# Who converts the rounded Gelu for the down product, and a normalisation moved ahead of two scans, in a one-core language-model tower

## The chip, the core and the metric

One core of a Trainium2 chip runs the whole kernel. Its engines are TensorE (PE in the profile, with its weight loads as PEld), VectorE (DVE), ScalarE (ACT), GpSimd (POOL) and SyncE (SP), which issues the transfers. The metric is the device time of one execution in microseconds, lower is better. The kernel before took 518.05 us, the median of three runs (517.4, 518.05 and 518.55). Times are given in us throughout; a time of day such as "at 259.45" counts from the start of the span.

## The reference

4 x 1024 token ids are turned into rows of 256 numbers by three small sine layers (`tok`), then pass a block with a gated scan and a gated product (`attn`), then a feed-forward block (`ffn`) with a Gelu made of 32 straight pieces and rounded to multiples of 1/256:

```
h = tok(ids)                                  # 3 sine layers, then a 64 -> 256 product
h = h + attn(layernorm(h))                    # second normalisation inside
h = h + ffn(layernorm(h))                     # "third normalisation" is this layernorm

attn: xn = rmsnorm(x);  g, v, d = xn@Wg+bg, xn@Wv+bv, xn@Wd+bd
      x  = x + scan(h_t = a_t*h_{t-1} + s_t),  s = sigmoid(g)*tanh(v),  a = 0.001+0.998*sigmoid(d)
      x  = x + (silu(xn@W_gate) * (xn@W_up)) @ W_out            # 256 -> 768 -> 256
ffn:  u  = round256(x@w1 + b1)                                  # 256 -> 1024
      u  = round256(interp(u, 33 breakpoints on [-4,4], exact gelu there))   # 0 below, u above
      out = round256(u@w2 + b2)                                 # 1024 -> 256
round256(x) = round(256*x)/256
```

## The kernel before

The 4096 tokens are worked in eight chunks of 512 (`NCH` = 8). Every engine runs its own program, and only semaphores join them. Each program is a `body(i, first, pair_)` that runs ten times, i = 0 to 9: passes 0, 1, 8 and 9 are written out, and passes 2 to 7 are three turns of a loop with an even and an odd pass in each. A pass works on three chunks at once: chunk i in its first part (embedding, gate/value/decay products, scan, second normalisation), chunk i-1 in its middle (gated product, third normalisation, feed-forward up product), chunk i-2 at its end (down product and output). So pass 1 has no down product yet, pass 8 has no scan any more, and pass 9 is only the last down product.

Within an engine the order is the order of the code. TensorE's pass is: embedding of chunk i (L447), six gate and up pairs with the output product behind them (L495, L511), the six gate/value/decay products (L482), half of the down product of chunk i-2 (`down`, L522), the transposes of the third normalisation's output (`to_columns`, L488), a quarter of `down`, then a wait for both parts of the transposed tile `xtb`, and then for both scans, the transposes of the scan (L622), and the eight up products of the feed-forward block (L495 on `xtb`), with the last quarter of `down` and the transposes for the next pass between them.

What VectorE does in the middle of a pass: it adds the output product onto the stream (L986), takes the statistics (L921, L926), from which GpSimd makes 1/sqrt(variance) with a power (L397, L399), multiplies gate and value (L1002, twice), runs the two scans (L1011, `for k in range(KD)`), and between the two it subtracts the mean and scales, the third normalisation (`third_norm`, L955, four instructions). In even passes a small copy of the scan's last column (L1020) follows. Then it writes the low part of `xtb` (`lo_parts`, L880), for which ScalarE has copied the high part (`hi_parts`, L671) after TensorE's transposes. GpSimd also makes the scans' decay (`decay`, L358, once for each half), the second one behind the power. A tile `X_hi` holds a value rounded for TensorE and `X_lo` the rest, so most products run three times.

The Gelu is done in four steps q = 0 to 3 of two blocks (1024 columns) each. ScalarE writes the up product as an int16 (L785), finds the segment (`segments`, L677) and takes the exact Gelu at both ends of it (`grid_values`, L685 and L686). VectorE takes the fraction and the difference and multiplies them (`slopes`, L886, L888, L891), then adds it to the lower end and rounds (`values`, L897, L900). L900 rounds by adding and subtracting one large number, and writes `ffn`, the stationary operand of `down`. The tables `GRID` (ScalarE) and `LATE` (VectorE) say behind which of the six gate and up pairs of the next pass the steps q = 2 and 3 come. In pass 8 all four steps are done at once, and the last down product (`last_down`, L536) takes them as they come.

Of the kernel before, what the change touches and what calls it, by code (L numbers as in the profile page):

```python
# [22 lines left out]
I32 = mybir.dt.int32  # L23
# [15 lines left out]
STEP = ROUND / QUANT  # L39
SEG = 64  # L40
# [10 lines left out]
GRID = ((2, 0), (2, 1)), ((3, 0),), ((3, 1),), (), (), (), ()  # L51


def tower(nc, ids, ids_rows, w_sine, w_emb, impulse, vectors, w_gvd, w_gu, w_out, f_w1, f_w2, f_b2,
# [12 lines left out]
    with ExitStack() as ctx:  # L67
# [574 lines left out]
        def _(act):  # L642
# [45 lines left out]

            def turns_of(n):

                layer, j = divmod(n, NPAIR)
                act.wait_ge(s_tok_mm, n + 1)
                nc.scalar.activation(turns[:, j], mmb[j][:], ACT.Identity, bias=bias_t[:, layer:layer + 1],
                                     scale=2 * TURNS if layer == 0 else TURNS).then_inc(s_tok_t, 1)
# [23 lines left out]
            def body(i, first, pair_):  # L718
# [15 lines left out]
                if active(first, 1):  # L734
# [3 lines left out]
                    for f in range(FS + 1):  # L738
# [11 lines left out]
                        if active(first, 2):  # L750
                            for q, step in GRID[f]:
                                (segments, grid_values)[step](i - 2, q)
# [8 lines left out]
                if active(first, 0):  # L761
                    wait(act, xs_rdy, i, 1)
                    wait(act, gvd_mm, i, NG, behind=1)
                    nc.scalar.activation(xsp[0][:], xs, ACT.Copy).then_inc(xs_hi[0], 1)
                if active(first, 0):
# [14 lines left out]
                for b in range(FF):  # L780
# [11 lines left out]
                    if active(first, 1) and (b == 2 or first == NCH and b in (4, 6)):  # L792
                        grid_values(i - 1, b // 2 - 1)
# [4 lines left out]
                if active(first, 1):  # L798
                    grid_values(i - 1, FP - 1 if first == NCH else 1)
# [5 lines left out]
        def _(dve):  # L805
# [76 lines left out]
            def slopes(c, q):  # L882
# [8 lines left out]
                V.tensor_tensor(g[:, 1], g[:, 1], num2[:, q], ALU.mult).then_inc(prod_rdy[0], 1)  # L891

            def values(c, q):
# [3 lines left out]
                V.scalar_tensor_tensor(out=g[:, 0], in0=g[:, 1], scalar=1.0 / SEG, in1=g[:, 0], op0=ALU.mult,  # L897
                                       op1=ALU.add).then_inc(interp_rdy[0], 1)
                wait(dve, interp_rdy, c, q + 1)
                V.tensor_scalar(ffn[:, 2 * q:2 * q + 2].rearrange("p b n -> p (b n)"), g[:, 0], STEP, STEP, ALU.add,  # L900
                                ALU.subtract).then_inc(ffn_rdy[0], 1)
# [27 lines left out]
            def body(i, first, pair_):  # L929
# [68 lines left out]
                if active(first, 0):  # L998
                    for k in range(KD):
# [4 lines left out]
                        if first == 0 and k == 0:  # L1004
                            split_lo(1, st_gu, wgu, 1)
                for k in range(KD):
# [5 lines left out]
                    if k == 0 and active(first, 1):  # L1012
                        third_norm(i - 1)
# [86 lines left out]
```

## Time and profile before

| | |
|---|---|
| median of three runs | 518.05 us |
| the profiled execution, its own time | 517.49 us |
| its span, first to last instruction | 515.7 us |
| PE busy | 482.7 us (94%) |
| PEld busy | 396.1 us (77%) |
| DVE busy | 397.2 us (77%) |
| ACT busy | 278.3 us (54%) |
| POOL busy | 120.9 us (23%) |
| chain that ended last, by engine | PE 77%, DVE 13%, ACT 6% |
| L900, x32 | 23.7 us busy, 740 ns each |
| period of a loop pass | 54.87 us |

Busy time is counted per engine, and the engines work beside each other, so the shares do not add up to one. The chain that ended last follows the work back from the last instruction, at each step to what released it. Matmuls are pipelined: the record of one overlaps the next, and from one start to the next is what it takes. The same holds on VectorE and ScalarE, where the next instruction begins 0.05 to 0.1 us before the end of the record ahead of it.

### The profile page before, as it was taken

The page shows a single profiled execution, that of the slowest core. Times are in us where ns is not written, and L with a number is a line of the kernel's source. Part 1 is how long each engine was busy: PE and PEld are TensorE (multiplying, and loading weights), DVE is VectorE, ACT ScalarE, POOL GpSimd, SP SyncE. Part 2 cuts the span into 40 slices and gives each one's busy share as a digit, 9 for nine tenths or more (in the row PEclk, how much of TensorE's full clock was granted, in tenths as well). Part 3 has the DMA queues.
Part 4 walks back from the last instruction along what each step waited for, and adds up shares of the span by engine and source line. Part 5 has one row for each costly group of instructions (what it writes and reads, how often), then busy time and mean ns, then how long its engine had stood idle before and what let it go on. Part 6 is the DMA issues. An engine that isn't in the chain of part 4 may idle for free.

```text
span 515.7 us, 6982 instructions
## 1 busy us (share of the span) xinstructions
PE 482.7 (94%) x2356; PEld 396.1 (77%) x2356; DVE 397.2 (77%) x647; ACT 278.3 (54%) x436; POOL 120.9 (23%) x150
## 2 busy tenths in 40 slices
PE   7867999889999999999999999999999999999954
PEld 4325678568898888888897889888988888789844
DVE  5845664668996899689977998789968996896595
ACT  4876412498147933685348714891478335930580
POOL 1041630221522062205121332205220621000000
PEclk8875999999999999999999999999999999999996
DMA  8600000000001000100001000100010001000101
GB/s 250 210 1 1 0 0 1 0 2 1 0 2 42 0 2 0 42 1 0 0 0 41 0 0 0 41 0 0 0 41 0 0 0 37 4 1 2 41 0 41
DMA packets 7855, 10.34 MB, mean 20 GB/s; under 512 B 733, under 2 KB 6942, under 8 KB 7838
## 3 DMA queue, kind: packets, MB, share of 16 engines
q1 hardware_dynamic: 7838, 10.12, 6.0%
q8 instruction: 9, 0.15, 0.1%
q14 instruction: 8, 0.07, 0.0%
HBM read 5.93 MB, written 4.19 MB: 20 GB/s over the span
## 4 chain that ended last, share of the span: by engine, by line
PE 77%; DVE 13%; ACT 6%; issue 1%; DMA 1%; POOL 0%; POOLq 0%; SPq 0%; DVEq 0%; ACTq 0%
PE bank L495 37%; PE bank L511 16%; PE bank L522 9%; PE bank L482 6%; PE bank L488 3%; PE bank L622 2%; PE bank L447 2%; DVE wf_lo L874 1%; DVE arena L891 1%; DVE arena L897 1%; DVE arena L888 1%; DVE arena L916 1%; DVE bank L910 1%; DVE arena L831 1%; PE bank L467 1%
## 5 line engine op out<-in xcount | busy, mean ns | idle before, releaser
L511 PE MATMUL bank<-wout,sw 128*128 128x256 f32 x384 | 88.1, 379 | 0.0
L495 PE MATMUL bank<-xt_a_hi,wgu_hi 128*128 128x512 f32 x192 | 81.3, 423 | 4.2 <-DVE xt_a_lo L880 1.8
L511 PEld LDWEIGHTS bank<-wout,sw 128*128 128x128 f32 x384 | 72.2, 190 | 10.3
L495 PE MATMUL bank<-xt_a_hi,wgu_lo 128*128 128x512 f32 x192 | 75.6, 394 | 0.0
L495 PE MATMUL bank<-xt_a_lo,wgu_hi 128*128 128x512 f32 x192 | 75.5, 393 | 0.0
L743 ACT ACTIVATE arena<-bank 128x512 f32<-128x512 f32 x48 | 28.4, 593 | 79.3 <-PE bank L495 78.9
L888 DVE TENSOR_TENSOR arena<-arena 128x1024 f32<-128x1024 f32 x32 | 44.0, 1374 | 22.3 <-ACT arena L686 22.3
L785 ACT ACTIVATE arena<-bank,vecs 128x512 int16<-128x512 f32 x64 | 42.6, 679 | 33.0 <-PE bank L495 33.0
L522 PE MATMUL bank<-wf_hi,ffn 128*128 128x256 f32 x224 | 54.5, 283 | 0.0
L522 PE MATMUL bank<-wf_lo,ffn 128*128 128x256 f32 x224 | 53.6, 279 | 0.0
L495 PE MATMUL bank<-xt_b_hi,wf_hi 128*128 128x512 f32 x128 | 52.5, 410 | 0.7
L495 PE MATMUL bank<-xt_b_hi,wf_lo 128*128 128x512 f32 x128 | 50.6, 395 | 0.0
L495 PE MATMUL bank<-xt_b_lo,wf_hi 128*128 128x512 f32 x128 | 50.6, 395 | 0.0
L770 ACT ACTIVATE arena<-bank,vecs 128x512 f32<-128x512 f32 x48 | 32.7, 688 | 26.3 <-PE bank L482 26.3
L495 PEld LDWEIGHTS bank<-xt_a_hi,wgu_hi 128*128 128x128 f32 x192 | 36.5, 190 | 13.0 <-issue 3.9
L495 PEld LDWEIGHTS bank<-xt_a_lo,wgu_hi 128*128 128x128 f32 x192 | 36.5, 190 | 7.9
L522 PEld LDWEIGHTS bank<-wf_lo,ffn 128*128 128x128 f32 x224 | 42.1, 188 | 0.5
L522 PEld LDWEIGHTS bank<-wf_hi,ffn 128*128 128x128 f32 x224 | 42.0, 188 | 0.5
L495 PEld LDWEIGHTS bank<-xt_a_hi,wgu_lo 128*128 128x128 f32 x192 | 36.4, 190 | 7.2
L965 DVE SCALAR_TENSOR_TENSOR arena<-arena,bank 128x512 f32<-128x512 f32 x48 | 32.5, 676 | 11.9 <-ACT arena L743 11.9
L891 DVE TENSOR_TENSOR arena<-arena 128x1024 f32<-128x1024 f32 x32 | 39.3, 1229 | 1.1
L897 DVE SCALAR_TENSOR_TENSOR arena<-arena 128x1024 f32<-128x1024 f32 x32 | 39.0, 1220 | 0.4
(118 smaller groups left out, 905.9 us busy)
## 6 DMA issues: line engine op xcount, KB each, us to landing
out<-arena SPq DMA_DIRECT2D x7, 512.0 KB, 2.9
arena<-f_w SPq DMA_DIRECT2D x2, 1024.0 KB, 13.0
arena<-w_gu SPq DMA_DIRECT2D x1, 1536.0 KB, 8.4
arena<-w_gvd SPq DMA_DIRECT2D x1, 768.0 KB, 5.0
arena<-w_out SPq DMA_DIRECT2D x1, 768.0 KB, 10.1
out<-arena SPq DMA_DIRECT2D x2, 256.0 KB, 2.1
arena<-ids SPq DMA_DIRECT2D x2, 128.0 KB, 3.6
arena<-w_sine SPq DMA_DIRECT2D x1, 192.0 KB, 3.8
```

The lines of the kernel that those rows point to most:

```text
L482: mm = pe.matmul(dst, lhs, rhs, start=n == 0, stop=n == len(terms) - 1)
L488: mm = pe.transpose(trb[k][:, t * P:(t + 1) * P], src[:, t, k * P:(k + 1) * P], ident[:])
L495: mm = pe.matmul(dst, lhs, rhs, start=n == 0, stop=n == len(terms) - 1)
L511: mm = pe.matmul(dst, sw[:, a, rows_], wout[0][:, f, :], start=f == 0 and t % 2 == 0, stop=f == FS - 1 and t % 2 == 1, skip_group_check=True)
L522: mm = pe.matmul(mmb[use % 4][:, t % 2 * D:(t % 2 + 1) * D], ffn[:, b, t * P:(t + 1) * P], wf2[e][:, b, :], start=b == 0 and e == 0, stop= ...
L743: nc.scalar.activation(th[:, f % 2], mmb[(GU0 + 2 * f) % 4][:], ACT.Tanh, scale=0.5).then_inc(th_rdy[0], 1)
L770: nc.scalar.activation(gvd[:, g, k], mmb[(GVD0 + n) % 4][:], ACT.Tanh, bias=gvd_b[:, g, k:k + 1], scale=1.0 if g == 1 else 0.5).then_inc(g ...
L785: nc.scalar.activation(num[:, b], src, ACT.Identity, bias=f1_b[:, b:b + 1]).then_inc(num_rdy[0], 1)
L888: V.tensor_tensor(g[:, 1], g[:, 1], g[:, 0], ALU.subtract).then_inc(diff_rdy[0], 1)
L891: V.tensor_tensor(g[:, 1], g[:, 1], num2[:, q], ALU.mult).then_inc(prod_rdy[0], 1)
L897: V.scalar_tensor_tensor(out=g[:, 0], in0=g[:, 1], scalar=1.0 / SEG, in1=g[:, 0], op0=ALU.mult, op1=ALU.add).then_inc(interp_rdy[0], 1)
L965: V.scalar_tensor_tensor(out=th[:, f % 2], in0=th[:, f % 2], scalar=1.0, in1=gate, op0=ALU.add, op1=ALU.mult).then_inc(sg_rdy[0], 1)
```

## The change

The rounding now comes from a write as int32. The product of `slopes` is scaled by 256/64 as well, `values` adds 256 times the lower end and writes the sum as int32 into the grid tile, and L900 is gone from VectorE. ScalarE has a new function `ffn_values`, which reads the int32, multiplies by 1/256 and writes `ffn`; it is called four times a pass, and the table `GRID` is laid out anew for it. The third normalisation now stands in front of both scans instead of between them.

```
-GRID = ((2, 0), (2, 1)), ((3, 0),), ((3, 1),), (), (), (), ()
+GRID = ((0, 2), (2, 0)), ((2, 1),), ((3, 0), (1, 2), (3, 1)), (), ((2, 2),), (), ()
...
+            def ffn_values(c, q):
+
+                wait(act, interp_rdy, c, q + 1)
+                nc.scalar.activation(ffn[:, 2 * q:2 * q + 2].rearrange("p b n -> p (b n)"),
+                                     grid[:, q % RG, 0].bitcast(I32), ACT.Copy, scale=1.0 / QUANT).then_inc(ffn_rdy[0], 1)
...
                             for q, step in GRID[f]:
-                                (segments, grid_values)[step](i - 2, q)
+                                (segments, grid_values, ffn_values)[step](i - 2, q)
...
+                if active(first, 2) and first <= NCH:
+                    ffn_values(i - 2, FP - 1)
...
                     if active(first, 1) and (b == 2 or first == NCH and b in (4, 6)):
+                        if b == FF - 2:
+                            ffn_values(i - 1, 0)
                         grid_values(i - 1, b // 2 - 1)
...
                 if active(first, 1):
-                    grid_values(i - 1, FP - 1 if first == NCH else 1)
+                    if first == NCH:
+                        ffn_values(i - 1, 1)
+                        grid_values(i - 1, FP - 1)
+                        for q in range(2, FP):
+                            ffn_values(i - 1, q)
+                    else:
+                        grid_values(i - 1, 1)
...
-                V.tensor_tensor(g[:, 1], g[:, 1], num2[:, q], ALU.mult).then_inc(prod_rdy[0], 1)
+                V.scalar_tensor_tensor(out=g[:, 1], in0=g[:, 1], scalar=QUANT / SEG, in1=num2[:, q], op0=ALU.mult,
+                                       op1=ALU.mult).then_inc(prod_rdy[0], 1)
...
-                V.scalar_tensor_tensor(out=g[:, 0], in0=g[:, 1], scalar=1.0 / SEG, in1=g[:, 0], op0=ALU.mult,
+                V.scalar_tensor_tensor(out=g[:, 0].bitcast(I32), in0=g[:, 0], scalar=QUANT, in1=g[:, 1], op0=ALU.mult,
                                        op1=ALU.add).then_inc(interp_rdy[0], 1)
-                wait(dve, interp_rdy, c, q + 1)
-                V.tensor_scalar(ffn[:, 2 * q:2 * q + 2].rearrange("p b n -> p (b n)"), g[:, 0], STEP, STEP, ALU.add,
-                                ALU.subtract).then_inc(ffn_rdy[0], 1)
...
+                if active(first, 1):
+                    third_norm(i - 1)
                 for k in range(KD):
...
-                    if k == 0 and active(first, 1):
-                        third_norm(i - 1)
```

VectorE in the even pass of the loop, before: the two products of gate and value (L1002), a scan (L1011), the third normalisation (L955), the other scan, the copy of the last column, and the low part of `xtb` (L880). Rows named ISA or REGISTER_ALU prepare a wait.

```order
L1002 SCALAR_TENSOR_TENSOR arena<-arena 128x512
L240 ISA
L1011 SCALAR_TENSOR_TENSOR arena<-arena 128x512
L955 TENSOR_SCALAR arena<-arena,mv,rstd 128x256 x4
L240 REGISTER_ALU
L1011 SCALAR_TENSOR_TENSOR arena<-arena 128x512
L1020 COPY carry<-arena 128x2
L240 REGISTER_ALU
L880 TENSOR_TENSOR xt_b_lo<-bank,xt_b_hi 128x512 x2
```

The same place in the changed kernel, where L1015 is the product, L968 the normalisation, L1026 the scan, L1033 the copy and L895 the low part:

```order
L1015 SCALAR_TENSOR_TENSOR arena<-arena 128x512
L968 TENSOR_SCALAR arena<-arena,mv,rstd 128x256 x4
L239 ISA
L1026 SCALAR_TENSOR_TENSOR arena<-arena 128x512
L239 REGISTER_ALU
L1026 SCALAR_TENSOR_TENSOR arena<-arena 128x512
L1033 COPY carry<-arena 128x2
L239 REGISTER_ALU
L895 TENSOR_TENSOR xt_b_lo<-bank,xt_b_hi 128x512 x2
```

The normalisation has moved over the first scan; nothing stands any longer between the last gate and value product and the normalisation's wait for GpSimd's power.

ScalarE at the end of pass 8, before: the last int16 writes (L785), the last segment (L677) and the Gelu pairs (L685, L686) of q = 2 and q = 3.

```order
L785 ACTIVATE arena<-bank,vecs 128x512
L685 ACTIVATE arena<-arena 128x1024
L686 ACTIVATE arena<-arena,quarter 128x1024
L785 ACTIVATE arena<-bank,vecs 128x512
L677 ACTIVATE arena<-arena,floor_t 128x1024
L685 ACTIVATE arena<-arena 128x1024
L686 ACTIVATE arena<-arena,quarter 128x1024
```

And in the changed kernel, where L792 is the int16 write, L676 the segment, L684 and L685 the Gelu pair, and L691 the new conversion:

```order
L792 ACTIVATE arena<-bank,vecs 128x512
L691 ACTIVATE ffn<-arena 128x1024
L684 ACTIVATE arena<-arena 128x1024
L685 ACTIVATE arena<-arena,quarter 128x1024
L792 ACTIVATE arena<-bank,vecs 128x512
L676 ACTIVATE arena<-arena,floor_t 128x1024
L691 ACTIVATE ffn<-arena 128x1024
L684 ACTIVATE arena<-arena 128x1024
L685 ACTIVATE arena<-arena,quarter 128x1024
L691 ACTIVATE ffn<-arena 128x1024 x2
```

Two conversions stand in front of the last Gelu pair, one of them before the pair of q = 2, and two behind it.

## Rows read from the trace of the kernel before

**Rows 1.** Busy time by engine, even pass 4 (columns PE, PEld, DVE, ACT, POOL, clock)
```profile
216.46:271.33 54.87, 54.75 (x286) 47.00 (x286) 45.90 (x76) 31.30 (x51) 14.93 (x17) 1.00 0.03 10
```

**Rows 2.** Timeline of VectorE, even pass 4 (start us, us, engine, line)
```profile
257.11 1.29 DVE L1002 SCALAR_TENSOR_TENSOR arena<-arena 128x512 f32<-128x512 f32 x2
258.32 1.22 DVE L1011 TENSOR_TENSOR_SCAN arena<-arena 128x512 f32<-128x512 f32 x1
259.45 1.63 DVE L955 TENSOR_SCALAR arena<-arena,mv,rstd 128x256 f32<-128x256 f32 x4
261.00 1.21 DVE L1011 TENSOR_TENSOR_SCAN arena<-arena 128x512 f32<-128x512 f32 x1
...
262.51 1.29 DVE L880 TENSOR_TENSOR xt_b_lo<-bank,xt_b_hi 128x512 fp32r<-128x512 f32 x2
```

**Rows 3.** Timeline of TensorE's weight loads, pass 4, at the scan's transposes
```profile
263.77 0.19 PEld L522 LDWEIGHTS bank<-wf_lo,ffn 128*128 128x128 f32 x1
...
264.03 0.86 PEld L622 LDWEIGHTS bank<-ident,arena 128*128 128x128 f32 x8
```

**Rows 4.** Timeline of GpSimd, even pass 4
```profile
257.35 0.47 POOL L397 TENSOR_SCALAR pin<-mv 128x4 f32<-128x4 f32 x1 [0.25 <-DVE mv L926]
257.90 1.36 POOL L399 TENSOR_TENSOR rstd<-pin,expo 128x4 f32<-128x4 f32 x1
259.35 0.63 POOL L358 TENSOR_SCALAR arena<-arena 128x512 f32<-128x512 f32 x1
```

**Rows 5.** Timelines of VectorE and GpSimd, odd pass 3
```profile
206.17 1.28 DVE L1011 TENSOR_TENSOR_SCAN arena<-arena,carry 128x512 f32<-128x512 f32 x1
207.64 1.29 DVE L880 TENSOR_TENSOR xt_b_lo<-bank,xt_b_hi 128x512 fp32r<-128x512 f32 x2 [0.19 <-ACT xt_b_hi L671]
...
202.90 1.49 POOL L399 TENSOR_TENSOR rstd<-pin,expo 128x4 f32<-128x4 f32 x1
```

**Rows 6.** Timeline of pass 8, the same work with no scan near
```profile
475.70 0.20 POOL L397 TENSOR_SCALAR pin<-mv 128x4 f32<-128x4 f32 x1 [36.15 <-DVE mv L926]
...
475.98 1.02 POOL L399 TENSOR_TENSOR rstd<-pin,expo 128x4 f32<-128x4 f32 x1
...
477.04 1.38 DVE L955 TENSOR_SCALAR arena<-arena,mv,rstd 128x256 f32<-128x256 f32 x4 [1.49 <-POOL rstd L399]
```

**Rows 7.** Timelines of VectorE, GpSimd and TensorE, pass 1 and its end
```profile
96.68 1.29 DVE L880 TENSOR_TENSOR xt_b_lo<-bank,xt_b_hi 128x512 fp32r<-128x512 f32 x2 [0.15 <-ACT xt_b_hi L671]
...
113.02 1.28 DVE L880 TENSOR_TENSOR xt_a_lo<-bank,xt_a_hi 128x512 fp32r<-128x512 f32 x2
...
91.80 1.49 POOL L399 TENSOR_TENSOR rstd<-pin,expo 128x4 f32<-128x4 f32 x1
...
114.70 0.59 PE L495 MATMUL bank<-xt_a_hi,wgu_hi 128*128 128x512 f32 x1 [1.75 <-DVE xt_a_lo L880]
```

**Rows 8.** Groups by line (busy us, mean ns of one, idle before)
```profile
L897 DVE SCALAR_TENSOR_TENSOR arena<-arena 128x1024 f32<-128x1024 f32 x32 | 39.0, 1220 | 0.4
...
L685 ACT ACTIVATE arena<-arena 128x1024 f32<-128x1024 int16 x32 | 33.8, 1055 | 0.6
...
L900 DVE TENSOR_SCALAR ffn<-arena 128x1024 fp32r<-128x1024 f32 x32 | 23.7, 740 | 1.1
```

**Rows 9.** Timelines of the end of pass 8 and of pass 9
```profile
502.91 1.22 DVE L888 TENSOR_TENSOR arena<-arena 128x1024 f32<-128x1024 f32 x1
...
499.15 1.06 ACT L685 ACTIVATE arena<-arena 128x1024 f32<-128x1024 int16 x1
500.12 1.13 ACT L686 ACTIVATE arena<-arena,quarter 128x1024 f32<-128x1024 int16 x1
...
507.43 0.58 PE L536 MATMUL bank<-wf_hi,ffn 128*128 128x256 f32 x1 [2.02 <-DVE ffn L900]
```

**Rows 10.** Windows where TensorE stood or had just stood (clock after POOL)
```profile
114.70:116.00 1.30, 1.30 (x4) 1.01 (x5) 0.35 (x1) 0.92 (x1) 0.00 (x0) 0.60 0.06 13
...
444.00:445.20 1.20, 0.12 (x2) 0.04 (x1) 1.20 (x3) 1.06 (x2) 0.00 (x0) 1.00 0.00 0
```

More of the change, by code:

```diff
@@ L38 @@
 QUANT = 256.0
-STEP = ROUND / QUANT
 SEG = 64
```

## The prediction, made before the changed kernel ran

> **What bounds the kernel now.** I read the page first (TensorE busy 94% of the span), then the busy time by stretch. In a loop pass TensorE is busy 54.75 of 54.87 us at full clock [rows 1], while VectorE is busy 45.90 and ScalarE 31.30. So in passes 2 to 7 time taken off VectorE is worth nothing by itself; only what makes TensorE wait counts. Next I read the timelines for the points where TensorE takes something from VectorE, looking for the one with the least room. It is the low part of `xtb`, L880: in pass 4 it runs from 262.51 to 263.80 [rows 2], and TensorE's weight loads, 0.12 apart in the down product, go from 263.77 to 264.03 there [rows 3]. That hand-over has 0 to 0.17 us of room: none if the gap of 0.26 is already a wait for L880, 0.17 if a hand-over takes 0.06 and the rest is the sequencer passing three waits. I take 0.1. Outside the loop VectorE and ScalarE are on the path in two places: at the end of pass 1, where TensorE stands 1.75 us for the low part of `xta` [rows 7], and in passes 8 and 9, where the last step of the Gelu sets when the last down product begins [rows 9].
>
> **The change part by part.**
>
> *L900 goes.* 32 instructions of 740 ns, 23.7 us of VectorE [rows 8]. Its place ahead of the next instruction is 0.61 us from start to start. In the loop this is covered by TensorE, which is full; what is late next is the hand-over above, and L900's absence does not reach it, since the stage before it starts from TensorE's output product, and the second L1002 waits for ScalarE's fifth gate/value/decay output. At the end of pass 1 and in pass 8 it counts (below).
>
> *The multiply and the add of `slopes` and `values`.* Both are now the form of L897, 1220 ns [rows 8], as before within 10 ns. The int32 write I take as free; to be dearer it would have to run at less than one element a step, and nothing in the rows says so. Bounds: 0 to 0.05 us for each of the two on the path at the end.
>
> *The conversion on ScalarE.* Such a Copy of 1024 columns from int32 is not in the trace. The nearest are L685, 1055 ns [rows 8], and L686 with a bias, 1.13 us [rows 9]; from start to start a Gelu takes 0.97 [rows 9]. I take 0.95 as its place and 1.05 as its length, with bounds of 0.9 and 1.15. In the loop four of them make 3.8 us, on an engine idle for 23.6 of 54.87 us. Queued behind the first three are the Tanh of pairs 1 to 3, of which only that of pair 3 comes later than before, by about 2 us, while its consumer on VectorE has the Gelu of q = 2 to do first. The fourth waits for the add of q = 3 and stands ahead of the six gate/value/decay outputs; that add is done before TensorE has the first of them. I cost all this at nothing.
>
> *The third normalisation moves over the first scan.* This is the main term. It needs GpSimd's power, which ends at 257.90 + 1.36 = 259.26 [rows 4]. Before, VectorE filled that time with a scan (258.32 to 259.45) and then found the power done. Now VectorE stands from 258.32 until it is there, and both scans come behind the normalisation. Nothing is won on TensorE for it: the transposes L488 follow the down product without a wait. What is queued behind the standing VectorE is both scans, the copy and L880, so all of them come later. Even pass, by start-to-start times of [rows 2]: normalisation at 259.20 (0.1 taken off for a power that runs partly alone, 0.04 added for the hand-over), first scan 1.55 later at 260.75, second scan 1.13 later at 261.88, L880 1.51 later at 263.39, against 262.51 before. That is 0.88 late; less 0.1 of room, TensorE stands 0.78 us longer. Odd pass: the power ends at 202.90 + 1.49 = 204.39 [rows 5], normalisation at 204.33, scans at 205.88 and 207.07 (1.28 less the overlap of 0.09 is 1.19 each), L880 at 208.26 against 207.64, 0.62 late, 0.52 with the room off. Three of each: 3 x (0.78 + 0.52) = 3.9 us. The stand does not shrink later in the pass, because everything behind L622 on TensorE moves with it.
> Bounds: the power may run in 1.02 as in pass 8 [rows 6], starting where it does now, which takes 0.3 and 0.4 off; then the loop costs 3 x (0.5 + 0.2) = 2.1. At the other end the power is not shortened and there is no room: 3 x (0.98 + 0.72) = 5.1.
>
> In [rows 4] and [rows 6] the power takes 1.36 beside products and a scan and 1.02 alone, and L955 takes 1.63 beside the decay and 1.38 alone. The Trainium skill, GPSIMD Engine Reference, Specifications, says that GpSimd shares its SBUF interfaces with VectorE and contends with VectorE instructions that have two SBUF inputs or run in a two-port mode. By that rule the scan, which reads two tiles, slowed the power, and with it gone perhaps two thirds of the extra 0.34 to 0.47 go: the normalisation would start about 0.15 earlier than I take, and the loop would cost 3.0 rather than 3.9.
>
> *Pass 1.* The power ends at 93.29 [rows 7], so the normalisation starts at 93.3, the scans at 94.85 and 96.04, then the small scaling of b2 and L880 at about 97.6 against 96.68: TensorE's L622 comes 0.9 later, and the rest of the pass with it. Then L900 is missing in front of the low part of `xta` (start 113.02 [rows 7]), which gives back 0.6 to 0.7. Sum +0.2, between 0 and +0.5.
>
> *Passes 8 and 9.* Before, VectorE set the pace here: its last difference L888 began at 502.91 though the Gelu pair was there at 501.25 [rows 9], and TensorE began on the last step at 507.43. Now each step costs VectorE 0.7 us less and ScalarE 0.95 more, and ScalarE sets the pace. Two conversions stand ahead of the last pair, which ends at 501.25 + 1.9 less 0.13 (the pair waited that long for its segment before) = 503.02. Then difference, multiply and add take 1.25 + 1.26 + 1.22 = 3.74 with hand-over, until 506.8, and a conversion of 1.05 follows, until 507.91, TensorE 507.97. Against 507.43 that is +0.55, between +0.4 and +0.8. The conversion is now on the path, and longer than L900 was.
>
> *The sum.* 3.9 + 0.2 + 0.55 = 4.65. The profiled execution took 517.49 (1.8 us of it around the span), so 522.1 by its own time. The median of the runs is 0.56 above it, which would make 522.7; I say 522.4.
>
> **The rivals.**
>
> *A. Not slower: the power and the normalisation run at their lone prices.* With VectorE standing, L397 could take 0.20, the power 1.02 and L955 1.30 from start to start [rows 6]. Then the normalisation starts at 257.18 + 0.28 + 1.02 + 0.08 = 258.56, L880 at 258.56 + 1.30 + 1.13 + 1.51 = 262.50, just when it did. It decides at that point: a normalisation before 258.6 in an even pass costs the loop nothing, and the sum is +0.75, 518.2 to 518.8. Against it: the two gate and value products still run beside L397 and the start of the power, and the decay still begins 0.09 after the power, beside the normalisation [rows 4].
>
> *B. The clock at the loop's entry.* After the 1.75 us stand TensorE's clock is at 0.60 and then 0.50 of full [rows 7, 10], its 1.2 GHz level; eight matmuls there come 0.43 apart instead of 0.23, 1.6 us. I expect that stand to be 1.1 to 1.2 us. In [rows 10] a stand of 1.1 us at 444.0 left the clock at 1.00. If it stays up, the sum is 4.65 - 1.6, 520.5. Against it: pass 1 now has a new stand of about 1 us ahead of L622. With A as well, the change would be faster: 517.0.
>
> *C. The clock in the loop.* The new stands of 0.5 to 0.8 us could pull the clock down each time: 1.6 x 6 more, 532. The row at 444.0 speaks against it.
>
> *D. ScalarE late.* If the int32 Copy took twice what I say, the fourth conversion would end about 1.2 us after the time of the first gate/value/decay output; the six outputs catch up 0.1 each, so the second scan's decay would be about 0.6 late in every pass, and the end 2 us: 528. Rows of the same size at 1.05 and 1.13 speak against it.
>
> **How the numbers follow.** Forecast 0.68, with its own range 520.5 to 524.3 from the bounds above (2.1 + 0 + 0.4 to 5.1 + 0.5 + 0.8). A alone 0.10, B alone 0.09, A with B 0.05, C 0.04, D 0.04. The range of 8 in 10 reaches to A below and stops short of C and D above: 518.5 to 524.8. About 0.2% (1 us) is what a measurement of this kernel tells from no change. Faster: A with B, and part of A, 0.08. Same: most of A, and what is left of B with the low bounds, 0.12. Slower: the rest, 0.80.
>
> **What would show it.** In the timeline of VectorE the normalisation should be preceded by a stand of 0.7 to 1.0 us released by GpSimd's power, and L895 should begin 0.5 to 1.0 us later against the first weight load of the down product. Busy time by stretch should show loop passes of 55.4 to 55.7 us, with TensorE's busy time still near 54.75; even passes should lose more than odd ones. A new wait of TensorE's L621 or its weight load for `xt_b_lo` should carry nearly all of it. ScalarE should show 32 conversions near 1.05 us. In pass 8 the last difference should wait for ScalarE. A loop pass still at 54.9 would prove the main term wrong, and then A; a mean conversion beyond 1.2 us would point to D.

## The result, and where the time went

| | before | changed |
|---|---|---|
| median | 518.05 us (516.65 to 518.77, 5 runs) | 520.75 us (520.18 to 522.63, 5 runs) |
| profiled execution, its own time and span | 517.49 and 515.7 us | 520.18 and 518.4 us |
| DVE busy / ACT busy | 397.2 / 278.3 us | 377.5 / 309.4 us |
| PE busy | 482.7 us | 481.9 us |

The changed kernel is slower: the ratio to the kernel before is 1.0066, with an interval of 1.0041 to 1.0091. I had forecast 522.4 us, so the time lies 1.65 us below the forecast and inside the range. VectorE was relieved of 20 us and the kernel still lost time.

The loop passes lost more than I forecast. Busy time by stretch of the changed kernel, passes 3 to 5 (columns as in [rows 1]):

```profile
160.80:216.51 55.71, 54.88 (x286) 47.00 (x286) 43.39 (x71) 35.06 (x55) 14.76 (x17) 1.00 0.03 10
216.51:272.35 55.84, 54.89 (x286) 47.00 (x286) 43.48 (x72) 35.31 (x55) 14.65 (x17) 1.00 0.03 10
272.35:328.08 55.73, 54.89 (x286) 46.99 (x287) 43.58 (x71) 35.07 (x55) 14.70 (x17) 1.00 0.03 9
```

Against 54.87 in [rows 1] a pass takes 0.84 (odd) to 0.97 (even) more, while its TensorE work is the same within 0.15. The waits of the changed kernel name the place (engine, what waits, for what: us in total, times, longest):

```profile
DVE arena L968 <- POOL rstd L398: 7.8, 8, 1.5
...
PE bank L621 <- DVE xt_b_lo L895: 5.8, 7, 1.1
```

And the timeline of even pass 4 shows the chain, VectorE with GpSimd and TensorE's weight loads (start, us, engine, line; in square brackets the idle time before and what ended it); it answers to [rows 2 to 4]:

```profile
256.84 1.62 DVE L1015 SCALAR_TENSOR_TENSOR arena<-arena 128x512 f32<-128x512 f32 x2
257.24 0.50 POOL L396 TENSOR_SCALAR pin<-mv 128x4 f32<-128x4 f32 x1
...
257.83 1.49 POOL L398 TENSOR_TENSOR rstd<-pin,expo 128x4 f32<-128x4 f32 x1
...
259.35 1.79 DVE L968 TENSOR_SCALAR arena<-arena,mv,rstd 128x256 f32<-128x256 f32 x4 [0.90 <-POOL rstd L398]
259.40 0.63 POOL L357 TENSOR_SCALAR arena<-arena 128x512 f32<-128x512 f32 x1
...
261.06 2.33 DVE L1026 TENSOR_TENSOR_SCAN arena<-arena 128x512 f32<-128x512 f32 x2
...
263.52 1.29 DVE L895 TENSOR_TENSOR xt_b_lo<-bank,xt_b_hi 128x512 fp32r<-128x512 f32 x2
...
263.82 0.19 PEld L521 LDWEIGHTS bank<-wf_lo,ffn 128*128 128x128 f32 x1
265.05 0.86 PEld L621 LDWEIGHTS bank<-ident,arena 128*128 128x128 f32 x8 [1.04 <-issue]
```

VectorE stands 0.90 us for the power; L895 ends at 264.81 and the weight load comes at 265.05, 0.24 later. Before, L880 ended at 263.80 and the load came at 264.03, 0.23 later [rows 2, 3]. The hand-over is the same, so I read it as TensorE already waiting for this tile before the change, with no room; experiment 4 tests that. From the last down load to L621 the gap grew from 0.26 to 1.23.

The whole difference between the two profiled executions, from mark to mark (a mark is the start of one instruction in both; each row is the time from the mark of the row above):

| stretch | before | changed | difference | what it holds |
|---|---|---|---|---|
| start to the scan's transposes, pass 1 | 98.07 | 98.80 | +0.73 | +1.03 wait at L621, -0.3 already there before any edited line (the ids' transfer, 3.3 against 3.6 us) |
| to the first gate product of pass 2 | 16.63 | 15.75 | -0.88 | low part of `xta` no longer behind L900 |
| to the seventh triple of up products, pass 2 | 46.88 | 46.25 | -0.63 | +0.9 wait at L621, -1.55 clock |
| passes 3 to 7 | 274.35 | 278.83 | +4.48 | five waits at L621 |
| to the first gate product of pass 8 | 9.26 | 8.49 | -0.77 | the same place as above, at the loop's exit |
| to the first int16 write of pass 8 | 37.70 | 37.82 | +0.12 | |
| to the last step of the last down product | 24.54 | 25.41 | +0.87 | the conversions |
| to the first output add of that step | 2.96 | 1.72 | -1.24 | clock |

These make 2.68, against 2.7 between the spans. A triple of up products is the three products of one block, and this mark also parts the passes below. Sorted: seven waits at L621 +6.4, the tail +1.0, the two places where L900 had stood before `xta` -1.65, the transfer -0.3, TensorE's clock -2.8.

The clock rows. In the kernel before TensorE's clock went to 0.60 at the loop's entry [rows 10]; in the changed kernel it stayed up there (1.00, the 2.4 GHz level), and it was down earlier, and up again, at the very end:

```profile
114.55:116.00 1.45, 1.45 (x6) 1.23 (x7) 0.09 (x1) 1.45 (x2) 0.00 (x0) 1.00 0.04 11
500.00:507.00 7.00, 4.96 (x26) 4.66 (x25) 4.75 (x6) 6.88 (x8) 0.00 (x0) 0.55 0.00 0
507.00:511.35 4.35, 2.75 (x22) 2.55 (x20) 3.14 (x3) 1.44 (x2) 0.00 (x0) 0.95 0.00 0
511.35:513.00 1.65, 1.65 (x14) 1.65 (x15) 0.00 (x0) 0.00 (x0) 0.00 (x0) 1.00 0.00 0
```

The same end of the kernel before, whose last step began at 507.43:

```profile
507.43:509.50 2.07, 2.07 (x9) 2.07 (x10) 0.00 (x0) 0.00 (x0) 0.00 (x0) 0.50 0.00 0
```

The end of pass 8 in the changed kernel, ScalarE and VectorE and TensorE's last step:

```profile
503.21 1.04 ACT L691 ACTIVATE ffn<-arena 128x1024 fp32r<-128x1024 int32 x1
...
504.34 1.06 ACT L684 ACTIVATE arena<-arena 128x1024 f32<-128x1024 int16 x1
...
505.30 1.13 ACT L685 ACTIVATE arena<-arena,quarter 128x1024 f32<-128x1024 int16 x1
...
506.47 1.23 DVE L903 TENSOR_TENSOR arena<-arena 128x1024 f32<-128x1024 f32 x1 [0.81 <-ACT arena L685]
...
508.99 1.22 DVE L913 SCALAR_TENSOR_TENSOR arena<-arena 128x1024 int32<-128x1024 f32 x1
510.25 1.06 ACT L691 ACTIVATE ffn<-arena 128x1024 fp32r<-128x1024 int32 x1 [2.86 <-DVE arena L913]
...
511.35 0.39 PE L535 MATMUL bank<-wf_hi,ffn 128*128 128x256 f32 x1 [1.60 <-ACT ffn L691]
```

The last difference now waits for ScalarE, and the conversion stands between the last add and TensorE. The conversion ahead of the Gelu pair occupies ScalarE for 1.13 us (503.21 to 504.34).

### The profile page after: what moved, and what is told of

It is laid out like the page before. It is cut to its first block, busy times and chain, and to the rows that moved or that the text cites. A ratio compares the mean times of both kernels' runs of the same rounds, so it can differ in the third digit from the quotient of the medians.

```text
span 518.4 us, 6988 instructions
## 1 busy us (share of the span) xinstructions
PE 481.9 (93%) x2356; PEld 394.9 (76%) x2356; DVE 377.5 (73%) x615; ACT 309.4 (60%) x468; POOL 119.8 (23%) x150
## 4 chain that ended last, share of the span: by engine, by line
PE 66%; DVE 14%; ACT 10%; issue 4%; POOL 4%; DMA 1%; POOLq 0%; DVEq 0%; SPq 0%; ACTq 0%
PE bank L494 37%; PE bank L510 16%; PE bank L481 4%; DVE arena L1026 3%; PE bank L521 3%; POOL rstd L398 2%; PE bank L621 2%; DVE arena L968 2%; PE bank L446 2%; ACT arena L792 2%; PE bank L487 1%; ACT arena L777 1%; DVE xt_b_lo L895 1%; DVE wf_lo L889 1%; DVE arena L929 1%
## 5 line engine op out<-in xcount | busy, mean ns | idle before, releaser
L792 ACT ACTIVATE arena<-bank,vecs 128x512 int16<-128x512 f32 x64 | 42.7, 679 | 39.5 <-PE bank L494 39.5
L903 DVE TENSOR_TENSOR arena<-arena 128x1024 f32<-128x1024 f32 x32 | 44.0, 1374 | 29.8 <-ACT arena L685 29.8
L691 ACT ACTIVATE ffn<-arena 128x1024 fp32r<-128x1024 int32 x32 | 34.0, 1061 | 18.0 <-DVE arena L913 17.7
```

The costliest lines, as they stand in the source:

```text
L691: nc.scalar.activation(ffn[:, 2 * q:2 * q + 2].rearrange("p b n -> p (b n)"), grid[:, q % RG, 0].bitcast(I32), ACT.Copy, scale=1.0 / QUANT ...
L792: nc.scalar.activation(num[:, b], src, ACT.Identity, bias=f1_b[:, b:b + 1]).then_inc(num_rdy[0], 1)
L903: V.tensor_tensor(g[:, 1], g[:, 1], g[:, 0], ALU.subtract).then_inc(diff_rdy[0], 1)
```

## Experiments

Two questions: which edit costs what, and what sets the size of each cost. The theory after the comparison was: the moved normalisation costs 0.9 a pass because TensorE had no room at L621, and the conversion gains at the two `xta` places and loses in the tail. The rivals were that the conversion on ScalarE, not the normalisation, delays the loop, and that a good part of the difference is TensorE's clock.

**1. The normalisation's move alone**, on the kernel before.

```
+                if active(first, 1):
+                    third_norm(i - 1)
                 for k in range(KD):
...
-                    if k == 0 and active(first, 1):
-                        third_norm(i - 1)
```

> The kernel before with the third normalisation in front of both scans and nothing else. Theory S (VectorE stands for GpSimd's power, and the scans and the low part of xtb come later): loop passes of 55.7 to 55.9 us instead of 54.87, +5.4 over passes 2 to 7, and +1.0 in pass 1, with no L900 taken away to give it back; about +6.4 us at TensorE's first up product of pass 8, 4.8 if the clock stays up at the loop's entry. Theory C (the new conversions on ScalarE are what lengthens the passes): passes stay at 54.9 and the time within 0.5 us of before.

Measured: 521.73 us (519.7 to 522.59, 6 runs), ratio 1.0086 (1.0061 to 1.0112); the first up product of pass 8 came at 485.81 against 481.29, 4.5 us later. Passes 3 to 7 take 55.72 and 55.84 in turn, as in the changed kernel, and so do the waits:

```profile
DVE arena L955 <- POOL rstd L399: 7.8, 8, 1.5
...
PE bank L622 <- DVE xt_b_lo L880: 5.8, 7, 1.1
```

So the loop's loss is all the normalisation's. The lower of the two sums, 4.8, in which the clock stays up, was the nearer one. TensorE stood 1.63 at the loop's entry, hardly less than the 1.75 of [rows 7], and yet its clock stayed up. The timeline, and the busy time there (columns as in [rows 1]):

```profile
115.41 0.49 PE L495 MATMUL bank<-xt_a_hi,wgu_hi 128*128 128x512 f32 x1 [1.63 <-DVE xt_a_lo L880]
```

```profile
114.00:116.00 2.00, 0.59 (x3) 0.51 (x4) 1.50 (x3) 2.00 (x3) 0.00 (x0) 1.00 0.00 0
```

**2. The conversion alone**: the changed kernel with the normalisation back between the scans.

> The changed kernel with the third normalisation back between the scans: the int32 write and ScalarE's conversion alone. Theory S: loop passes back at 54.9 us, VectorE stands nowhere for the power; pass 1 0.6 shorter; the last down step begins 0.9 us later against the start of the feed-forward product in pass 8 than before. Sum +0.3 by waits; with the clock up at the loop's entry (1.5 us) and in the last down step (1.2 us), -2.4, so 515.5 to 518.5. Theory C: passes of 55.7 us or more and a time of 521 or more.

Measured: 515.12 us (513.11 to 517.42, 12 runs), ratio 0.9959 (0.994 to 0.9979). This half of the change makes the kernel faster. The time is below the 515.5 to 518.5 that I expected; what that sum lacked is the 0.76 at the loop's exit, and it had 0.6 for the 0.88 in pass 1. Its passes take 54.87, no L621 waits for VectorE's low part, and mark by mark it has the changed kernel's other differences: first gate product of pass 8 0.76 earlier after the loop, last step 0.88 later after the first int16 write. The rival that ScalarE's conversions delay the loop falls. The 0.76 also belongs to L900: the stand there is 1.08 in experiment 1, which keeps L900, and 0.36 here. The two profiled executions, changed and this one, lie 6.5 apart at the last output (513.07 against 506.55), seven waits of 0.93.

**3. The normalisation moved further**, in front of the gate and value products as well, on the changed kernel. If the products slow the power, it must now run at its lone price.

```
+                if active(first, 1):
+                    third_norm(i - 1)
                 if active(first, 0):
                     for k in range(KD):
                         wait(dve, gvd_th, i, 3 * k + 2)
...
-                if active(first, 1):
-                    third_norm(i - 1)
                 for k in range(KD):
```

> The changed kernel with the third normalisation moved once more, in front of the two gate and value products as well, so that VectorE does nothing at all beside the power. If the products were what slows GpSimd, L397 takes 0.20 and the power 1.02 instead of 0.50 and 1.49. If both are only slow in this place for GpSimd's own reasons, they stay at 0.50 and 1.49. Whichever it is, the products then come behind the normalisation, so the passes should be no shorter than 55.6.

Measured in one run: 524.85 us, passes of 56.12 and 56.25. Even pass 4:

```profile
259.20 0.20 POOL L396 TENSOR_SCALAR pin<-mv 128x4 f32<-128x4 f32 x1
...
259.48 1.01 POOL L398 TENSOR_TENSOR rstd<-pin,expo 128x4 f32<-128x4 f32 x1
...
260.52 1.79 DVE L968 TENSOR_SCALAR arena<-arena,mv,rstd 128x256 f32<-128x256 f32 x4 [1.64 <-POOL rstd L398]
```

The power is back at 1.01, the price of pass 8 [rows 6]. What had slowed it is therefore VectorE's gate and value product, not the scan. The other kernels say the same. Beside a scan and beside nothing it takes the same time: 1.49 in experiment 2, where the scan runs behind the product, and 1.49 in the changed kernel, where VectorE stands; 1.36 and 1.34 in the kernel before [rows 4] and in experiment 1. And the excess over 1.01 goes by how long the product runs beside it: 0.50 us (257.90 to 258.40 in [rows 2, 4]) with 0.35 of excess, 0.63 in the changed kernel and 0.62 in experiment 2 with 0.48 each, about 0.47 in experiment 1 with 0.33, none here with none.

**4. Is there any room at L621?** The kernel before with one small statistics instruction put in front of the low part of `xtb`.

```
                 if active(first, 1):
+                    V.bn_stats(emb_st[:], wemb[0:HB, :])
                     lo_parts(i - 1, t4_hi, xtb, t4_lo)
```

> The kernel before with one more statistics instruction (65x256, about 0.35 us from start to start, its result not used) in front of the low part of xtb in every pass that has one. It measures the room of that hand-over. With no room on TensorE's side, only VectorE's own idle in front of L880 covers it (0.05 even, 0.2 to 0.3 odd): even passes +0.3, odd +0.1. With 0.17 us of room on TensorE's side: even +0.13, odd +0.

Measured: 518.41 us (517.69 to 519.78, 10 runs), ratio 1.0028 (1.0009 to 1.0046). The instruction slid into a gap that VectorE had there, so it delayed the low part by only 0.15 in even and 0.05 in odd passes, less than I wanted. But each pass grew by just that, 55.01 and 54.91 against 54.87. A delay of 0.05 passes through: the room is nothing. The instruction is on the kernel before, so L900 is still there. Of the stand at the loop's entry it shows something else: 1.61 us, shorter than experiment 1's, and yet the clock fell.

```profile
114.95 0.49 PE L495 MATMUL bank<-xt_a_hi,wgu_hi 128*128 128x512 f32 x1 [1.61 <-DVE xt_a_lo L880]
```

```profile
116.00:117.00 1.00, 1.00 (x4) 0.81 (x3) 0.94 (x1) 0.02 (x1) 0.00 (x0) 0.50 0.00 0
```

**5. Pass 8's conversions on VectorE**, all four, read from int32; based on experiment 2.

```
+            def converted(c, q):
+                wait(dve, interp_rdy, c, q + 1)
+                V.tensor_scalar(ffn[:, 2 * q:2 * q + 2].rearrange("p b n -> p (b n)"), grid[:, q % RG, 0].bitcast(I32),
+                                1.0 / QUANT, None, ALU.mult).then_inc(ffn_rdy[0], 1)
```

> The conversion alone (normalisation between the scans) with the four conversions of pass 8 back on VectorE, as a multiply from int32 by 1/256. It isolates what ScalarE's conversions cost at the end. Theory T (in pass 8 the conversion on ScalarE is the longer way: each takes a place of 1.14 us there, since the next Gelu waits for its own engine's conversion to end, and it stands behind the last add at 1.05 instead of 0.7): the last down step begins 0.9 us earlier against the up product of pass 8 than in e2. Rival (VectorE and ScalarE share the load better as in e2): it begins no earlier. The clock of the last step may hide either, by up to 1.5 us.

Measured: 515.95 us (median of 9 runs, one of them an outlier of 2695; the others 514.04 to 516.34, with a median of 515.5), ratio 0.9949 (0.9929 to 0.9969). From the first int16 write to the last step it takes 24.53, as before the change (24.54), against 25.41 with ScalarE's conversions. So all that ScalarE's conversions cost at the end is these 0.88. They do not show in the median. In the profiled execution the clock was at 0.50 in the last step, as before, which took 1.24 back; whether it is so in the other runs is not shown:

```profile
503.00:506.00 3.00, 1.26 (x6) 1.26 (x7) 1.65 (x2) 0.00 (x0) 0.00 (x0) 0.50 0.00 0
```

**6. The clock at the entry**: the kernel before with four products on data already there at the end of pass 1, meant to fill TensorE's stand.

> The kernel before with four more matmuls of 512 columns at the end of pass 1, results not used, which fill the stand of 1.75 us ahead of the loop's first gate product (they take about 1.7). If the stand is what lets the clock fall there, the clock stays at 1.00 in the profile and the median falls by up to 1.5 us; if the clock falls in only some executions, by less, and the runs scatter less. If the fall comes from what TensorE did earlier, the clock still falls and the time stays.

Measured: 518.31 us (515.76 to 519.35, 12 runs), ratio 1.0 (0.9979 to 1.0021). The stand and the fall are gone from the profiled execution (clock 1.00 from 114 to 118), but not the time. The products are the reason. I had expected 1.7 us for them; the trace has eight instructions for the four, and they take 3.43:

```profile
112.94 3.60 PE L427 MATMUL bank<-sines,ident 128*128 128x512 f32 x8
116.37 1.89 PE L447 MATMUL bank<-wemb,arena 65*128 65x256 f32 x8
117.91 0.58 PE L495 MATMUL bank<-xt_a_hi,wgu_hi 128*128 128x512 f32 x1
```

They do not only fill the stand but outlast it. From the first gate product of pass 1 to that of pass 2 it takes 57.57 against 56.20, so they cost 1.37; from there to that of pass 3 it takes 54.86 against 56.40, so the clock gives 1.54 back. The sum is -0.17. The unchanged median therefore does not price the clock at the entry: the added products cost about what the clock gave back.

**7 and 8. Pass 8's conversions on GpSimd** (q = 0 to 2, the last on VectorE), and the same with two of the filling products.

> A version meant to be faster: the conversion alone, with the first three conversions of pass 8 on GpSimd, idle there, and the last on VectorE. VectorE's cadence then is 4.0 us a step and ScalarE's 4.3, so ScalarE's Gelu pairs set the pace without any conversion between them: the last down step should begin 1.7 us earlier than in the kernel before and 2.6 earlier than in e2, counted from the up product of pass 8. Rival: GpSimd's conversions of 1024 columns contend with VectorE's two-input instructions, both stretch (VectorE's difference took 2.05 instead of 1.22 us beside such an addition in every pass), and the gain is under 1 us.

> The same with two more matmuls of 512 columns at the end of pass 1. The stand at the loop's entry is already down to 0.9 us without L900 and the clock stays up in the profiles of e2 and of the changed kernel, so this should change nothing beyond 0.2 us; if in other executions the clock still falls there, the median is up to 1 us better than e7's.

Measured: 514.08 us (513.16 to 516.19, 6 runs), ratio 0.9927 (0.9901 to 0.9953); and 515.78 us (513.68 to 516.57, 9 runs), ratio 0.9951 (0.9933 to 0.9969). GpSimd does a conversion in 1.08 us, but VectorE pays for it, as the rival had it:

```profile
499.51 1.08 POOL L414 TENSOR_SCALAR ffn<-arena 128x1024 fp32r<-128x1024 int32 x1 [3.75 <-DVE arena L915]
499.61 2.06 DVE L905 TENSOR_TENSOR arena<-arena 128x1024 f32<-128x1024 f32 x1
```

The difference takes 2.06 instead of 1.22, so the last step of experiment 7 came 24.89 behind the first write: 0.35 later than in the kernel before, where I had expected 1.7 earlier, and later than with VectorE alone. Its median is nevertheless 1.4 below experiment 5's without the outlier, which no mark of the tail explains; the intervals of the two ratios overlap. The filling products of experiment 8 again outlasted the stand: two of them made pass 1 0.5 longer (55.81 against 55.31), the clock was at 1.00 there without them as well, and the median is 1.7 higher, with intervals of the ratios that overlap.

**9. Pass 8's conversions divided**: q = 0, 1 and 3 on VectorE, q = 2 on ScalarE behind its last Gelu pair, where ScalarE has nothing else to do; based on experiment 2.

```
                     if first == NCH:
-                        ffn_values(i - 1, 1)
                         grid_values(i - 1, FP - 1)
-                        for q in range(2, FP):
-                            ffn_values(i - 1, q)
+                        ffn_values(i - 1, 2)
...
                         interpolate(i - 1, q)
+                        if q != 2:
+                            converted(i - 1, q)
```

> Edit: from the conversion-alone kernel (third normalisation back between the scans); in pass 8 the conversions of q = 0, 1 and 3 stand on VectorE (tensor_scalar from int32) and only that of q = 2 on ScalarE, behind its last Gelu pair. Theory (the tail is the longer of two chains: VectorE's four steps of difference, multiply, add and whatever conversion stands between them, and ScalarE's pairs with whatever conversion stands in front of them): nothing stands in front of a Gelu pair, and VectorE loses one conversion of 0.61 us place, so the last down product starts 23.9 us behind the first int16 write of the up product, against 24.5 with all four on VectorE and 25.4 in the changed kernel. Loop passes 54.9. Time, if TensorE's clock falls in the last step as with all four on VectorE, 515.3; if it stays up, 514. Rival (the last step waits for TensorE's partial products of q = 2, since they now come late): last step no earlier than 24.5 behind the first write, time 516.

Measured: 512.45 us (511.07 to 514.05, 6 runs), ratio 0.9896 (0.9874 to 0.9919), 5.4 us below the kernel before in the same session (517.81) and the best of all. The last step began 23.81 behind the first write (481.34 to 505.15), 23.9 expected, the median below both values I gave. From the first gate product of pass 1 to the first output add of the last step, the profiled execution is 5.0 shorter than that of the kernel before: 0.7 in the tail, 0.9 and 0.7 at the two `xta` places, 1.6 by the clock in pass 2 and 1.15 by the clock in the last step (1.81 against 2.96), with 0.1 lost in pass 8. So only 2.3 of it is waits that the edits took away; how much of the clock's part stands in the average run is open. ScalarE's conversion lies beside VectorE's difference, and neither is stretched:

```profile
500.41 1.06 ACT L691 ACTIVATE ffn<-arena 128x1024 fp32r<-128x1024 int32 x1 [0.72 <-DVE arena L909]
...
500.63 1.22 DVE L899 TENSOR_TENSOR arena<-arena 128x1024 f32<-128x1024 f32 x1
...
505.15 0.48 PE L535 MATMUL bank<-wf_hi,ffn 128*128 128x256 f32 x1 [0.18 <-DVE ffn L916]
```

TensorE had only just finished the step of q = 2 (its idle time is 0.18), so a tail shorter by more than that would have to make TensorE's steps earlier too.

**10. Why a conversion takes 1.13 of ScalarE and not 0.95**: experiment 2 with the conversions of q = 0 and 1 one instruction earlier, so that another instruction stands between each and the Gelu pair that waits for it (`grid_values` waits for `ffn_rdy`).

```
                         src = mmb[(FF10 + b) % 4][:]
+                        if first == NCH and b == FF - 2:
+                            ffn_values(c, 0)
...
+                    if first == NCH and b == FF - 1:
+                        ffn_values(i - 1, 1)
                     if active(first, 1) and b % 2 and (b < 4 or first == NCH):
                         segments(i - 1, b // 2)
```

> Edit: from the conversion-alone kernel; in pass 8 ScalarE's conversions of q = 0 and q = 1 are moved one instruction earlier each, ahead of the int16 write (q = 0) and ahead of the segment (q = 1), so that neither stands directly ahead of the Gelu pair that waits for it. Theory (a conversion costs 1.13 to 1.14 us instead of 0.95 because the next instruction on the same engine waits for its end by semaphore): both drop to 0.95 from start to start, so the last difference and the last down product come 0.38 us earlier against the first int16 write (25.4 to 25.0). Rival 1 (the conversion is simply slower than a Gelu in place, whoever follows): 1.13 stays and nothing moves. Rival 2 (the write of the last blocks, now 0.95 later, is waited for): the last step comes later than 25.4. Time within 0.4 us of the conversion-alone kernel's 515.1 either way.

Measured: 513.65 us (512.28 to 517.66, 10 runs), ratio 0.9936 (0.9911 to 0.996). ScalarE, around the second of the two conversions:

```profile
494.55 1.05 ACT L691 ACTIVATE ffn<-arena 128x1024 fp32r<-128x1024 int32 x1
495.49 1.14 ACT L676 ACTIVATE arena<-arena,floor_t 128x1024 int16<-128x1024 int16 x1
```

0.94 from start to start, the first one 0.95, and the last step 25.02 behind the first write against 25.42: 0.40 earlier, 0.38 expected. So the 0.19 each goes when another instruction stands between the conversion and the one that waits for it. The median is 1.5 below the 515.1 to which I had expected it within 0.4; the moved conversions account for 0.40 of that, the rest is open.

## Why the prediction was right, and where it was off

*What bounds the kernel.* Right. L900 and 20 us of VectorE were worth nothing in the loop (experiment 2: passes of 54.87), and the hand-over of `xtb` was the place.

*The loop: 3.9 forecast, about 5.4 measured for the same six waits, above the upper bound of 5.1.* The mechanism was right (experiment 1); this term was mis-sized. The passes took 55.71 to 55.84, where I had said 55.4 to 55.7. Four parts of it were off:

- I took 0.1 of room off each pass, where there is none (equal hand-over of 0.23 and 0.24; experiment 4).
- I took 0.1 off the power for running partly alone. It ended exactly as late as before, 42.81 us behind the start of the pass in even passes and 42.80 in odd ones, against 42.80 and 42.81. Its own length does not matter for that: in even passes it took 1.36 before and 1.49 in the changed kernel, and 1.34 in experiment 1, with the same end (42.80) and the same loss per pass.
- I took the normalisation's place as 1.55, from [rows 2]; it was 1.71 (259.35 to 261.06), since it is now released by GpSimd's power and lies wholly beside the decay that GpSimd starts 0.05 later, where it lay 0.1 less beside it before. That this overlap makes the 0.16 is my reading of the rows; no experiment took the decay away.
- In the other direction, and in even passes only, I carried over 1.51 from the start of the second scan to L880, which held idle time of VectorE. With VectorE late that idle time is gone: from the first scan to L895 it takes 2.46 (261.06 to 263.52), where I had 1.13 + 1.51 = 2.64.

The low part of `xtb` came 0.96 later in even passes, against 0.88 forecast, and 0.86 later in odd ones, against 0.62. So even and odd passes differ by 0.13 and not by the 0.26 forecast.

*The Trainium skill's rule.* The power took 1.49 with and without a scan beside it, and 1.01 once no product ran beside it (experiment 3). The Trainium skill, GPSIMD Engine Reference, Specifications, names VectorE instructions with two SBUF inputs, or in a 2-port mode, as those that contend with GpSimd. By that rule I had counted the scan too, for a loop cost of 3.0. Here the trace agrees for the product and for the difference of experiment 7, and does not for the scan, which reads two tiles as well. The measurement decides, and the lower sum was wrong.

*Pass 1: +0.2 forecast.* Its parts were +1.03 and -0.88, against +0.9 and -0.6 to -0.7; together +0.15.

*A step that I left out.* The low part of `xta` at the loop's exit also stood behind L900. TensorE's stand ahead of pass 8's first gate product was called "issue" in the trace; pass 8 has no embedding products to cover it. It shrank from 1.08 to 0.36:

```profile
448.12 0.47 PE L494 MATMUL bank<-xt_a_hi,wgu_hi 128*128 128x512 f32 x1 [0.36 <-issue]
```

That is -0.77, and I had even shown the stand itself [rows 10] for its clock, without asking what ended it.

*Passes 8 and 9: +0.55 forecast, within 0.4 to 0.8; +0.87 for the tail itself.* ScalarE set the pace and the conversion was on the path, as worked out; its length was right (1061 ns over 32 of them, 1.05 forecast), as was the int32 write, taken as free (L913 1232 ns in the mean of 32, L897 1220 before). Its place ahead of a Gelu pair was mis-sized: 1.13, not 0.95 (experiment 10), twice on the path. Another 0.12 came in pass 8 before the Gelu, unexplained.

*The rivals.* A fell: the power ended no earlier, and the normalisation became longer. C and D fell: the loop's clock is 1.00 in every pass, and the conversion delays nothing there. B came true in the profiled execution (clock 1.00 at the entry, -1.55), where I gave it 0.09 alone. The reason I gave for it, a shorter stand, is likely but not shown. For it: in all seven profiled kernels without L900 and without filling products the stand was 0.87 to 0.90 and the clock stayed at 1.00. Against its being the whole reason: with L900 the clock fell after stands of 1.75 and 1.61 (experiment 4) and stayed up through one of 1.63 (experiment 1).

*The time.* The waits came to about 5.5 where I had 4.65, and the clock gave 2.8 back in the profiled execution, of which no term of mine held the last step's 1.24. That part was luck: experiment 1 has the kernel before's tail unchanged, 24.54 from the first int16 write to the last step, and its clock was at 1.00 in the last step too (1.72 us), while experiment 4, with the same tail, had 0.50 (2.96 us). So the forecast of 522.4 and the measured 520.75 are near each other by terms that were off in both directions. The bounds that I gave are not exact sums either: 2.5 and 6.4 on the 517.75 that 522.4 rests on make 520.25 and 524.15, not 520.5 and 524.3.

By the medians the normalisation's move costs 0.86% alone (4.5 us) and the difference between the changed kernel and experiment 2 is 5.6 us; the profiled marks give 6.5. How much of the difference is the clock in the average run stays open, since experiment 6 cost in pass 1 what it gained in pass 2.

## What to carry to other kernels

An engine that is idle a quarter of the time can still stand on the path by one hand-over: before moving a step that waits for another engine in front of work that needs no wait, compare the end of the producing instruction with the start of the consumer in the trace; if the distance equals a bare hand-over, every tenth of a delay is paid in every pass. Work moved to an idle engine is best put where that engine has nothing behind it that waits for it: conversions in front of the Gelu pairs made the tail 0.88 us longer, one behind them, with the other three on VectorE, made it 0.7 shorter than before. And test the parts of a change apart: one half here was 0.4% faster and the other 0.9% slower.

## What the runs showed of the hardware that I had not expected

- Stands of TensorE of about the same length at the same place were followed by a fall of the granted clock in two profiled executions (1.75 before, 1.61 in experiment 4) and not in a third (1.63 in experiment 1); with the clock up, it took 45.3 us from the first gate product of pass 2 to the mark in its up products (experiment 2), against 46.9 with the fall. Products that fill such a stand must not outlast it: four took 3.43 us and cost 1.37 for the 1.54 that the clock gave back.
- The clock of the last step, 0.50 or 1.00, is worth 1.24 us for the same weight loads and products (2.96 against 1.72). It went neither with when that step came (1.00 at 504.83 in experiment 2, 0.50 at 504.74 in experiment 5) nor with the code of the tail (1.00 in experiment 1, 0.50 in the kernel before and in experiment 4).
- From the start of a conversion to that of ScalarE's next instruction it took 1.13 or 1.14 us where that one waits for the conversion by a semaphore, and 0.94 or 0.95 where it does not.
- GpSimd and VectorE slow each other in both directions: the 128x4 power lost 0.7 to 0.8 us for each us beside a gate and value product, and a VectorE difference of 1024 columns went from 1.22 to 2.06 beside GpSimd's 1.08 us conversion; a scan and a power did not disturb each other.
- Executions differ by up to 2.7 us before any edited line: the products on GpSimd's scaled sines start at 32.03 in experiment 10 and at 34.73 in experiment 9, and all later marks are shifted with them:

```profile
32.03 0.65 PE L474 MATMUL bank<-ident,usc 128*128 128x128 f32 x4 [0.95 <-POOL usc L376]
```

```profile
34.73 0.65 PE L474 MATMUL bank<-ident,usc 128*128 128x128 f32 x4 [0.76 <-POOL usc L376]
```

So experiment 9 has the longer span of the two profiled executions (512.3 against 510.7) and the shorter median. A single span of this kernel says little below 3 us, and 23 runs of the unedited kernel before had spans from 514.1 to 517.3; differences between marks in one stretch of the loop repeat to 0.05.
